# TensorE's programs of two attentions written out for all batches, in a four-layer gated transformer kernel

**Profiler page.** The page is one execution under the profiler, slowest core; times in us unless marked ns, Lnnn a source line. Parts: engine busy times, 40 slices in busy tenths (PEclk is TensorE's granted clock), DMA queues, the critical chain, the costliest instruction groups (busy, mean ns, idle before and its releaser), DMA issues. The chain is left out here.

```text
span 1067.5 us, 36527 instructions
## 1 busy us (share of the span) xinstructions
PE 923.6 (87%) x13140; PEld 656.2 (61%) x13185; DVE 767.7 (72%) x1951; ACT 684.2 (64%) x1339; POOL 644.9 (60%) x938
## 2 busy tenths in 40 slices
PE   0569898989898989959479979999679999999997
PEld 0548787878787878837235545555346666666665
DVE  4578787878686868837468757887447787778775
ACT  2248787878687868826247756777446666666664
POOL 3357666767585767753536756778725555555554
PEclk9969999999898989979779989999869999999999
DMA  7430000000000000000010000000000000000000
GB/s 202 124 94 14 13 12 14 15 13 15 13 12 13 12 13 12 8 1 2 1 30 18 18 13 14 16 18 9 2 1 2 12 11 11 10 0 10 10 10 11
DMA packets 36915, 22.10 MB, mean 21 GB/s; under 512 B 20470, under 2 KB 32300, under 8 KB 36780
## 3 DMA queue, kind: packets, MB, share of 16 engines
q1 hardware_dynamic: 35116, 18.85, 6.8%
q10 hardware_dynamic: 1664, 1.25, 0.4%
HBM read 12.74 MB, written 2.10 MB: 14 GB/s over the span
## 5 line engine op out<-in xcount | busy, mean ns | idle before, releaser
L1828 POOL TENSOR_TENSOR g_s<-g,g_s 128x512 f16<-128x512 f32 x128 | 145.6, 1158 | 141.5 <-ACT g_s L1861 141.5
L632 POOL TENSOR_TENSOR prob_lo<-prob,prob_hi 128x512 f16<-128x512 f32 x128 | 148.3, 1159 | 92.9 <-ACT prob_hi L692 87.5
L1374 POOL TENSOR_TENSOR pr_lo<-pr,pr_hi 128x512 f16<-128x512 f32 x128 | 144.0, 1157 | 75.9 <-ACT pr_hi L1441 75.9
L1854 ACT ACTIVATE silu<-bank,cols 128x512 f32<-128x512 f32 x128 | 86.9, 685 | 59.8 <-PE bank L117 58.9
L1960 DVE SCALAR_TENSOR_TENSOR g<-bank,cols,silu 128x512 f32<-128x512 f32 x128 | 94.0, 747 | 42.9 <-ACT silu L1854 21.9
L1440 ACT ACTIVATE pr<-bank 128x512 f32<-128x512 f32 x128 | 80.1, 626 | 40.1 <-PE bank L1662 40.1
L1861 ACT ACTIVATE g_s<-g 128x512 f16<-128x512 f32 x128 | 79.8, 628 | 32.9 <-DVE g L1960 21.1
L115 PE MATMUL bank<-zT,up 128*128 128x512 f16 x256 | 98.2, 383 | 0.0
L117 PE MATMUL bank<-zT,up 128*128 128x512 f16 x256 | 98.0, 383 | 0.0
L116 PE MATMUL bank<-zT,up 128*128 128x512 f16 x256 | 98.0, 383 | 0.0
L780 DVE TENSOR_REDUCE peak<-bank 128x4 bf16<-128x512 f32 x128 | 84.8, 683 | 14.3 <-PE bank L917 14.2
(11 more groups left out here) (293 smaller groups left out, 3396.4 us busy)
## 6 DMA issues: line engine op xcount, KB each, us to landing
ctx_in<-ctx SPq DMA_DIRECT2D x32, 64.0 KB, 1.8
ctxT<-xcT SPq DMA_DIRECT2D x32, 64.0 KB, 2.0
q_slots<-q_all SPq DMA_DIRECT2D x32, 64.0 KB, 1.9
x_out<-acc SPq DMA_DIRECT2D x8, 256.0 KB, 2.3
w_s<-L_ffn_W SPq DMA_DIRECT2D x1, 1024.0 KB, 10.1
k_groups<-k_all SPq DMA_DIRECT2D x32, 32.0 KB, 1.9
wq_s<-L_xattn_w_q SPq DMA_DIRECT2D x1, 512.0 KB, 3.9
wk_s<-L_xattn_w_k SPq DMA_DIRECT2D x1, 512.0 KB, 5.0
```

Source lines behind the costliest of these rows:

```text
L632: pool.tensor_tensor(prob_lo[:, par, :], prob[:, par, :], prob_hi[:, par, :], ALU.subtract).then_inc(problo_done, 1)
L1374: pool.tensor_tensor(pr_lo[:, g, :], pr[:, g, :], pr_hi[:, g, :], ALU.subtract).then_inc(c_lo, 1)
L1828: pool.tensor_tensor(g_s[:, e % 2, c, 1, :], g32[:, c, :], g_s[:, e % 2, c, 0, :], ALU.subtract).then_inc(g_lo, 1)
L1854: act.activation(silu[:, c, :], H1B[c][:, :], ACT.Silu, bias=b1_col[:, C * e + c:C * e + c + 1]).then_inc(silu_done, 1)
```

**Starting point.**

- time, median of 3 runs: 1067.33 us (1058.26 to 1069.99)
- profiled execution: 1069.43 us, its span 1067.5 us
- TensorE matmul (PE) busy: 923.6 us (87%), 13,140 matmuls
- VectorE (DVE) busy: 767.7 us (72%)
- ScalarE (ACT) busy: 684.2 us (64%)
- GpSimd (POOL) busy: 644.9 us (60%)
- granted TensorE clock, mean: 0.936
- instruction fetches (queue q8): 110 packets, 1.80 MB, 0.7% of the DMA engines

**Task.**

```python
x = x + tanh(g_xattn[0]) * attention_0(layernorm(x), ctx, ctx, w_q, w_k, w_v, w_o)     # H=16, D=64
x = x + tanh(g_ffn[0])   * mix_ffn(layernorm(x), W_r, W_k, W_v, mu_r, mu_k)
x = x + tanh(g_xattn[1]) * attention_1(layernorm(x), ctx, ctx, mask, Wq, bq, ...)      # H=16, D=8
x = x + tanh(g_ffn[1])   * experts(layernorm(x), Wg, W1, b1, A1, B1, ...)              # E=8, K=2

def attention(query, key, value, w_q, w_k, w_v, w_o):
    q, k, v = (split_heads(t) for t in (query @ w_q, key @ w_k, value @ w_v))
    attn = softmax(einsum('bhqd,bhkd->bhqk', q, k) * scale, axis=-1)
    return merge_heads(einsum('bhqk,bhkd->bhqd', attn, v)) @ w_o
```

**Patch.** TensorE's two loops become Python loops that are unrolled when the program is built. The order of TensorE's work, its waits and the programs of the other engines stay as they are. Semaphore values and buffer positions that a register held in the loop become constants.

```diff
@@ first attention, TensorE
-                with pe.Fori(0, QUADS) as i:
-                    for j in range(1, 5):
-                        step(4 * i + j, j % 2, 32 * i + 16 * (j // 2) + 32)
+                for b in range(1, B - 3):
+                    step(b, b % 2, 16 * (b // 2) + 32)
@@ second attention, TensorE
-                    sets_in(pe, run)
+                    run(0, 0, 1, 1, first=True)
+                    for s in range(1, SETS - 3):
+                        run(s, s % 2, s // 2 + 1, (s + 1) // 2 + 1)
+                    run(SETS - 3, 1, SETS // 2 - 1, SETS // 2)
+                    run(SETS - 2, 0, SETS // 2, SETS // 2, more=1)
+                    run(SETS - 1, 1, SETS // 2, 0, more=0)
```

**Forecast.** The prediction took TensorE as the limit where the change acts, and summed 32 + 7 - 2 = 37 us of gain to a forecast of 1030 us, range 1019 to 1043.

**Outcome.** The kernel now needs 3.9% less time.

The kernel became faster: 1023.47 us median (1022.78 to 1025.10, 4 runs) against 1067.08 us (1058.26 to 1069.99, 4 runs), a ratio of 0.9607 with a 95% interval of 0.9549 to 0.9664. The profiled execution has a span of 1021.1 us, 46.4 us less than before.

A forecast was written before the change was run, and what follows sets the result against it.

The forecast's parts named there:

- three terms of the sum: Whole kernel: 32 us gained in the first attention, 7 us in the second, 2 us given back for VectorE and GpSimd.
- TensorE is the limit around the change: Between the loop's returns, TensorE was said to be busy for all 12.00 us of a window, with about 233 matmuls.
- A return in the first attention costs 5.3 us, 32 us in all: First attention's loop, six returns: idle gaps of about 3.1 us plus half clock; one counted at 5.8 us, 5.3 us taken.
- The second attention's return costs 7 us, under its bound of 9.5: Second attention's one return: 4.3 us idle plus 5.2 us of missing clock bound it at 9.5 us; 7 us taken.
- The other engines' loops give back 2 us: VectorE and GpSimd, 86% and 74% busy in an undisturbed window, were allowed to take back 2 us of the gain.
- Nothing is added by a longer program: TensorE's unrolled program: instructions are fetched either way, and some 46 us without a jump show no gap; no cost added.
- The feared case: TensorE's jump-free program outruns its fetch, gaps return: 1067 us, or 1080 us; within 1% had 0.05, slower by over 1% 0.02.

**Why the prediction was right.**

The forecast was 1030 us in a range of 1019 to 1043, from 1067; the kernel takes 1023.5 us. The direction and the mechanism were right, and the gain was under-sized by 6.5 us.

The main cause of the gain is TensorE's return to the head of a loop whose iteration is long, in a stage where TensorE is the limit. Six such returns in the first attention took 34.4 us (380.9 us before, 346.5 after, between the same matmuls). By the trace 19.0 us of these are idle time, 3.0 to 3.4 us at each return, for which the profile shows no other engine and no data as the cause, and in each of which one block of instructions (16.4 KB) was fetched, and 15.0 us are a clock that stood at half, 1.2 instead of 2.4 GHz, for 3.4 to 6.8 us behind each gap. One return in the second attention took 8.1 us more. The runs show that length is what matters: with two steps in an iteration in place of four, TensorE's instruction queue fetched nothing for 301 us, 13 returns cost 2.8 us together, the longest "issue" wait was 0.6 us and the kernel took 1025.9 us; with fourteen steps, one return made a gap of 2.99 us and the kernel took 1027.2 us.

All three terms of the sum erred the same way, by 2.4, 1.1 and 2 us, so nothing in it was made good by an opposite error. Point by point:

- *TensorE is the limit around the change.* It held: in the first attention after the change it is busy for 345.59 of 346.5 us.
- *A return in the first attention costs 5.3 us, 32 us in all.* It measured 34.4 / 6 = 5.7 us. The one return that was counted in full gave 5.8 us; it was lowered to 5.3 because other returns looked cheaper. Two of the six were: by the clocks of the 12 us windows they lost 1.7 us of clock each, and the other four 3.4 us. The mean stays near the one that was counted, and the term was 2.4 us short. The prediction also put nine "issue" waits down to the returns; only six are returns (19.0 of the 20.8 us), the other three are of 0.5 to 0.7 us.
- *The second attention's return costs 7 us, under its bound of 9.5.* It measured 8.1 us. With the first attention written out and this return alone left it measured 10.9 us, so 9.5 us was no bound: there TensorE stood idle twice, for 3.5 and 1.6 us. VectorE, the next engine, is busy for only 162 of 208 us there; that this is why most of the price is paid was not tried.
- *The other engines' loops give back 2 us.* They gave back nothing that can be seen. VectorE and ScalarE are each busy for 10.6 of 12 us with TensorE never idle, so they are close, but TensorE is idle for only 0.9 us of the whole stage, which leaves no room for a cost of theirs. On ScalarE a return is 0.3 us, 6 times.
- *Nothing is added by a longer program.* It held: with the loops written out, no "issue" wait in the first attention is over 0.6 us. The feared case, a program that outruns the fetch of its instructions, did not come up; there were fewer fetches (95 against 110; within the first attention 54 against 66, two fewer for each return). That the two are blocks fetched past the loop's end, and of no use after the return, is likely and not shown.
- Ahead of the first attention's loop the profiled execution was 4.0 us shorter, with the same code. The kernels with two steps, with fourteen steps and with only the first attention written out stand at 69.1, 68.5 and 67.7 us at that point, where before has 71.9 and after 67.9. Of the 4.0 us, 2.6 lie before TensorE's first transposes of this stage (59.9 against 57.3 us), and 1.4 behind them, where the mean clock was 0.54 in before and 0.78 in after. The change has no part there that the trace shows, and why before is late was not tried; the prediction had nothing for it. The profiled execution of before, 1069.43 us, was itself 2.4 us over the median, so the 46.4 us between the two spans are more than the 43.6 us between the medians.

Why length matters is shown by the instruction fetches. The loop with two steps needed 49 fetches where the written-out program needed 95 and the loop with four steps 110, and in 301 us of that loop (102 to 403 us) queue q8 had none: the short iteration was kept and run from where it lay. The long one was fetched anew each time, with one fetch inside each gap. The page of the Trainium skill titled "Runtime: NRT & Kernel Launch", section "Instruction fetch mechanics", states that TensorE's instruction memory is 128 KiB, or 2,048 instructions, filled by DMA in blocks of 16 KiB (256 instructions), and that a taken branch to a target outside the present window of two pages waits for a fetch. The trace agrees on the block (1.80 MB in 110 fetches, 16.4 KB each) and on the wait (3.0 to 3.4 us). On the sizes it differs on both sides, and the measurement decides: the two-step iteration, with its weight loads at least 868 instructions and so more than three such blocks, came back without a fetch, which two pages of one block each would not allow; and the four-step one, some 1,850 instructions by the trace's records and so under 2,048, did not.

Where the limit lies is bracketed by the loops of this kernel, each matmul being a weight load and a multiply in the instruction count. An iteration with 434 matmuls (two steps) and that of TensorE's loop over the experts, with 624, return without a gap; those with 796 (second attention), 868 (four steps) and 3,038 (fourteen steps) do not. The expert loop's two returns lie in the last 285 us (736 to 1021 us), where the kernel after has these waits of PE and none on "issue" (total us, times, longest), and no fetch on q8 from 829.5 to 982.5 us:

```profile
PE bank L115 <- POOL g_s L1832: 4.3, 14, 1.7
PE bank L2030 <- DVE gate L1947: 2.8, 1, 2.8
PE bank L2036 <- ACT gateT L1852: 0.7, 1, 0.7
```

**What to carry to other kernels.**

An "issue" wait of about 3 us that comes back at a fixed distance, in front of the first matmul of a loop's body, is the loop's return; where TensorE is the limit it is worth its idle time and, here, up to as much again in clock (19.0 and 15.0 us over six returns). The sign of a body that is kept is in the instruction queue: no fetches while the loop runs (0 in 301 us here, against 47 written out). The cure is a body short enough for that, or no loop at all: here two steps in an iteration gave nearly all of the gain (a ratio to before of 0.9654 against 0.9607, 1025.9 against 1023.5 us) with half the fetches. On ScalarE, whose iteration here is some 170 instructions, the return was worth 0.3 us, and there is nothing to win.

**What the runs showed of the hardware that was not expected.**

- The price of a return depends on the length of what is repeated: 0.2 us with 434 matmuls in an iteration, 3.7 to 5.7 us with 868 and more.
- The clock does not fall behind every gap. Before, all six gaps of the first attention were followed by a stretch at half the clock, down to a mean of 0.72 over 12 us; the one gap of 2.99 us of the fourteen-step loop was not, in the one execution that was profiled. The seven stand in order of length: none behind 2.99 us, 3.4 us at half behind 3.01 and 3.06 us, 6.8 us behind 3.13 to 3.44 us. No run changed the gap alone, so that its length decides is not shown.
- A program of TensorE without a jump for 346 us, at 6,670 / 346.5 = 19.2 matmuls per us, each with a weight load, was fetched without a stall of over 0.6 us.
